# Two transformer blocks on one core: a weight buffer per layer, products moved to the start, and the projection moved one slot on

## The chip, the cores and the metric

The kernel runs on one core of a Trainium2 chip. The metric is the device time of one execution in microseconds (us). A core has engines that run their own instruction streams and meet only at semaphores: PE (TensorE, matmuls), DVE (VectorE), ACT (ScalarE), POOL (GpSimd) and SP (SyncE, which here only issues DMAs).

## The reference

Two conditioned transformer blocks follow each other on x of shape (8, 128, 144). The second has the same form with its own weights.

```python
ada = silu(c) @ W_ada + b_ada
shift_msa, scale_msa, gate_msa, shift_mlp, scale_mlp, gate_mlp = split(ada, 6)
h = layernorm(x) * (1 + scale_msa) + shift_msa
x = x + gate_msa * (attention(h) @ W_proj + b_proj)      # 16 heads of 9 columns
h = layernorm(x) * (1 + scale_mlp) + shift_mlp
x = x + gate_mlp * (gelu(h @ W_fc1 + b_fc1) @ W_fc2 + b_fc2)
```

## The kernel before

One batch element b (128 tokens on 128 partitions) is the unit of work. Products that need more precision than one pass gives are split in a high and a low part; `low_weights` on POOL (L332) makes the low parts of the fc1 and qkv weights from `raw_1` and `raw_q`, after ACT has cast the high parts (`high_weights`, L427). The fc1 weights have one buffer `w1` for both layers.

Each layer l is a row of hand-ordered slots, i from -3 to 9 (LAST = B + 1). Every engine has its own `slot(l, i)` (PE L1028, ACT L511, DVE L720, POOL L388), and the order of the calls in it is the order of the engine's instructions. In slot i, PE does in this order, for n = 8 l + i:

- `transpose_k(i+1)`, `transpose_h` of the norm that is due, `transpose_q(i+1)`, into banks b6, b5, b7;
- `transpose_ot(i-2)` (L949): the attention output of batch i-2 is turned into rows, in bank b4;
- `pair_x(i)` (L897): the first half of the exp scores of batch i-1, interleaved with the second half of the max scores of batch i;
- `qkv(i+2)`; `transpose_o(i-2)` (L960), the normalised output turned back into columns, again in b4; `pair_y(i)` (L908), the other halves;
- `transpose_q2(i)`, `project(i-2)` (L967), and `values(i-1)` (L938) in two halves, each of which waits for the exp of its half.

The other engines serve this. ACT copies out HT (`evac_ht`), Q1T (`evac_q1`), the first exp, the qkv result, oT (`evac_o`, L485), the cast of the next norm (`high_part`, L435), the second exp, Q2T and OT. DVE copies KT (`evac_kt`), divides by the row sums (`normalise`, L684), takes the row maxima (`neg_max`, L668, two per slot) and splits them (`split_max`), scales and shifts an MLP norm (`scale_mlp`, `shift_mlp`), makes the low parts of q and k (`low_qk`), gates the projection (`gate`, L695) and takes the statistics of a later norm. POOL does the reciprocal roots, the attention norms, the low parts of the norms, the weights' products and the first residual (`add_residual`, L384). From slot 5 on the norm in a slot is an MLP norm (`norms`, L198): its `shift_mlp` on DVE precedes `high_part` on ACT, which stands ahead of the second exp in ACT's stream.

Dummy matmuls (`keep_warm`, L814) stand where PE would idle. After slot 9 come the fc1 and fc2 matmuls of the layer, interleaved with slots -3 to -1 of the next.

The waits that hold the order around b4 are these lines: `transpose_ot` waits for `mul_done` (L952), so that the projection in the other columns of b4 has been read, `evac_o` waits for `t5_done` (L486), and `gate` for `proj_done` (L696).

Of the kernel before, what the change touches and what calls it, by code (L numbers as in the profile page):

```python
# [5 lines left out]
def dit_two_blocks(nc, x, cond_t, w_ada, w_qkv, w_proj, w_fc1, w_fc2, marks, out):  # L6
# [7 lines left out]
    F32 = mybir.dt.float32  # L14
# [33 lines left out]
    with ctx:  # L48
# [21 lines left out]
        w1 = sb("w1", [P, 3, MT * P], F32R)  # L70
# [19 lines left out]
        QK = sb("QK", [P, 3, 2, H * HP], F32R)  # L90
# [19 lines left out]
        ada_bank = [fc1_bank[0], b5]  # L110
# [103 lines left out]
        FIRST_NORMS = 3  # L214

# [8 lines left out]
        def _(sp):  # L224
# [70 lines left out]
            for half in range(2):  # L295
                load_ada(1, half)
            store_ada(0)
            load_mod1(0)
            sp.wait_ge(cleared, 3)
            load_fc1(0)  # L300
            load_proj(0)

            for l in range(L):
# [8 lines left out]
                if l + 1 < L:  # L312
                    store_ada(l + 1)
                    load_mod1(l + 1)
                    load_fc1(l + 1)
                    load_proj(l + 1)
# [7 lines left out]
        def _(pool):  # L324
# [7 lines left out]
            def low_weights(l, part, raw, w, n, hi, ready):  # L332

                pieces = [slice(c, min(c + P, n)) for c in range(0, n, P)]
# [11 lines left out]
                else:  # L346
# [3 lines left out]
                    last.then_inc(ready, 1)  # L350
# [37 lines left out]
            def slot(l, i):  # L388
# [19 lines left out]
            nc.gpsimd.memset(V[:].rearrange("p a (h r) -> p (a h) r", r=HP)[:, :, D:D + 1], 1.0)  # L408
            nc.gpsimd.memset(GE[:, :, MT - 1, :], 1.0).then_inc(pool_cleared, 1)
            inv_std(0)  # L410
            low_weights_first()
            for q in range(1, FIRST_NORMS):
                inv_std(q)
                low_part(q)
            pool.wait_ge(const_in, 16)
            for l in range(L):
                for i in range(LAST + 1):
                    slot(l, i)
# [7 lines left out]
        def _(act):  # L426
            def high_weights(part, l, raw, w, n, arrived, hi):  # L427

                act.wait_ge(arrived, 32 * (l + 1))
                if part == 0:  # L430
                    nc.scalar.copy(split_hi[:, 0:n], raw[:, 1, 0:n]).then_inc(hi, 1)
# [15 lines left out]
            def split_qkv(n):  # L447
# [5 lines left out]
                for k, slot in ((0, 0), (1, D)):  # L453
                    src = b5[:, k * C:(k + 1) * C].rearrange("p (h d) -> p h d", d=D)
                    dst = heads(QK[:, n % 3, k, :])[:, :, slot:slot + 2 * D].rearrange("p h (s d) -> p h s d", d=D)
                    nc.scalar.copy(dst, src.unsqueeze(2).broadcast_to([P, H, 2, D]))  # L456
                nc.scalar.copy(heads(V[:, n % 4, :])[:, :, 0:D],  # L457
                               b5[:, 2 * C:3 * C].rearrange("p (h d) -> p h d", d=D)).then_inc(split_done, 1)

# [51 lines left out]
            def slot(l, i):  # L511
                q0, n0 = 2 * B * l, B * l
                for q in transposes(i)[0:1]:
# [8 lines left out]
                if i in (1, 2):  # L522
                    high_weights(i - 1, l, raw_1, w1, MT * P, raw_1_in, w1_hi)
# [4 lines left out]
                if 0 <= i - 1 < B:  # L528
# [3 lines left out]
                if l + 1 < L and i == B - 1:  # L532
                    finish_ada(l + 1)
                if 0 <= i - 2 < B:
# [7 lines left out]
                if 0 <= i < B:  # L542
                    evac_q2(n0 + i)
                if 0 <= i - 1 < B:
# [3 lines left out]
                for q in transposes(i)[1:]:  # L548
                    evac_htm(q0 + q, n0 + q - B)
# [641 lines left out]
```

## Time and profile before

| what | us |
|---|---|
| median of 3 runs (182.6 to 182.85) | 182.78 |
| the profiled execution, its own time | 182.71 |
| its span, first to last instruction | 180.9 |

The profiled execution lies 0.07 below the median and has 1.8 around its span. Each row of a timeline gives the start, the duration, the engine, the line, the operation with the tiles and shapes, and in brackets how long the engine stood idle before it and what ended that. Successive instructions of an engine overlap by a little, so the pitch from start to start is smaller than the duration. The stretches that the rows call slots begin with `transpose_k` (from slot 7 on with `transpose_h`).

### The profile page before, as it was taken

How to read it: one execution, taken by the hardware profiler on the slowest of the kernel's cores; microseconds unless marked ns; L12 is line 12 of the kernel's file. 1: busy time of each engine (PE TensorE's matmuls, PEld its weight loads, DVE VectorE, ACT ScalarE, POOL GpSimd, SP SyncE). 2: the span in 40 equal slices, each digit the busy share in tenths (PEclk: the TensorE clock that was granted, in tenths of full speed). 3: DMA queues.
4: the chain of work that ended last, by engine and by line, in shares of the span. 5: the costliest groups of instructions: out<-in, count | busy, mean ns of one | idle time of the engine just before them, and what ended most of it. 6: DMA issues, size and time to landing. Idle time of an engine off the chain costs nothing.

```text
span 180.9 us, 5081 instructions
## 1 busy us (share of the span) xinstructions
PE 161.5 (89%) x1830; PEld 130.7 (72%) x1830; DVE 119.5 (66%) x327; ACT 116.0 (64%) x247; POOL 99.4 (55%) x274
## 2 busy tenths in 40 slices
PE   7896879999898999888898989999799999889994
PEld 6465667787686767677686978788587777678993
DVE  6669479899797656435145987989977866334222
ACT  3344578897687675764356676987777667764330
POOL 8654356998935639543776354888944325540000
PEclk9999999999999999999999999999999999999999
DMA  5909731233230005037000002330230000000111
GB/s 137 295 30 244 258 77 32 73 98 97 79 95 4 0 25 182 23 85 222 0 0 4 2 0 76 101 101 26 76 100 4 0 4 0 5 0 16 33 36 49
DMA packets 10134, 12.15 MB, mean 67 GB/s; under 512 B 878, under 2 KB 9718, under 8 KB 10110
## 3 DMA queue, kind: packets, MB, share of 16 engines
q1 hardware_dynamic: 9790, 11.76, 21.6%
q8 instruction: 15, 0.25, 0.5%
q10 hardware_dynamic: 320, 0.07, 0.2%
q14 instruction: 9, 0.07, 0.1%
HBM read 11.01 MB, written 0.81 MB: 65 GB/s over the span
## 4 chain that ended last, share of the span: by engine, by line
PE 51%; POOL 18%; DVE 12%; ACT 8%; issue 7%; DMA 1%; POOLq 0%; DVEq 0%; ACTq 0%
PE bank L1006 8%; PE S L988 8%; PE S L876 6%; PE bank L944 6%; DVE nm L672 5%; PE bank L823 4%; PE bank L817 3%; POOL rstd L364 3%; PE bank L971 3%; POOL w L349 2%; POOL w L345 2%; PE bank L844 2%; PE bank L834 2%; PE bank L928 2%; ACT Pr L476 2%
## 5 line engine op out<-in xcount | busy, mean ns | idle before, releaser
L672 DVE TENSOR_REDUCE nm<-S 128x8 f32<-128x1024 f32 x32 | 38.8, 1219 | 1.8 <-PE S L867 1.3
L476 ACT ACTIVATE Pr<-S 128x1024 f32<-128x1024 f32 x32 | 33.0, 1032 | 3.3 <-PE S L876 3.0
L380 POOL TENSOR_TENSOR HS<-hf,HS 128x128 fp32r<-128x128 f32 x29 | 13.4, 463 | 31.1 <-ACT HS L439 31.1
L876 PE MATMUL S<-Q2T,KT 32*128 32x128 f32 x256 | 21.1, 282 | 3.8 <-DVE nm L672 2.6
L876 PEld LDWEIGHTS S<-Q2T,KT 32*128 32x128 f32 x256 | 16.9, 185 | 9.7 <-ACT Pr L476 6.9
L1006 PE MATMUL bank<-w,GE 128*128 128x144 f32 (+1 forms) x160 | 22.7, 290 | 1.0 <-DVE HS L644 0.9
L988 PE MATMUL S<-HTM,w 128*128 128x512 f32 x80 | 23.1, 414 | 0.1
L1006 PEld LDWEIGHTS bank<-w,GE 128*128 128x128 f32 (+1 forms) x160 | 21.1, 190 | 2.1 <-ACT GE L504 1.3
L867 PE MATMUL S<-KT,Q1T 27*128 27x128 f32 x256 | 19.8, 283 | 0.5 <-ACT Q1T L464 0.5
L364 POOL TENSOR_TENSOR rstd<-veps,mhalf 128x1 f32<-128x1 f32 x32 | 17.6, 550 | 2.7
L944 PE MATMUL bank<-Pr,V 128*32 128x128 f32 x512 | 18.1, 277 | 0.3 <-ACT Pr L476 0.2
L823 PE MATMUL bank<-ident_r,HS 128*128 128x128 f32 x96 | 13.9, 254 | 4.1 <-POOL HS L382 2.1
L834 PE MATMUL bank<-wq,HT 128*128 128x432 f32 x64 | 16.5, 379 | 0.4 <-ACT HT L445 0.2
L867 PEld LDWEIGHTS S<-KT,Q1T 27*128 27x128 f32 x256 | 15.6, 185 | 1.1 <-issue 0.9
L363 POOL TENSOR_SCALAR veps<-mv 128x1 f32<-128x1 f32 x32 | 6.8, 212 | 17.4 <-DVE mv L603 15.6
L504 ACT ACTIVATE GE<-S 128x512 f32<-128x512 f32 (+1 forms) x20 | 11.2, 605 | 7.9 <-PE S L988 7.9
L657 DVE TENSOR_TENSOR QK<-bank,QK 128x144 fp32r<-128x144 f32 x32 | 8.3, 302 | 11.5 <-ACT V L457 11.4
L439 ACT CAST HS<-hf 128x144 fp32r<-128x144 f32 x32 | 10.4, 324 | 8.5 <-DVE hf L619 5.2
L988 PEld LDWEIGHTS S<-HTM,w 128*128 128x128 f32 x80 | 13.8, 188 | 2.5 <-ACT GE L504 0.4
L944 PEld LDWEIGHTS bank<-Pr,V 128*32 128x32 f32 x512 | 12.5, 109 | 3.7 <-ACT Pr L476 1.1
L823 PEld LDWEIGHTS bank<-ident_r,HS 128*128 128x128 f32 x96 | 10.0, 140 | 7.0 <-issue 4.2
L456 ACT CAST QK<-bank 128x288 fp32r<-128x288 f32 x32 | 11.2, 407 | 5.7 <-PE bank L834 5.7
(100 smaller groups left out, 336.4 us busy)
## 6 DMA issues: line engine op xcount, KB each, us to landing
MOD<-ada_scratch SPq DMA_DIRECT2D x12, 432.0 KB, 3.6
MOD<-ada_scratch SPq DMA_DIRECT2D x2, 864.0 KB, 6.8
wada<-in_w_ada SPq DMA_DIRECT2D x4, 216.0 KB, 4.2
raw<-in_w_fc SPq DMA_DIRECT2D x2, 288.0 KB
w<-in_w_fc SPq DMA_DIRECT2D x2, 288.0 KB
out_x<-X SPq DMA_DIRECT2D x8, 72.0 KB, 1.6
raw_q<-in_w_qkv SPq DMA_DIRECT2D x2, 216.0 KB
X<-in_x SPq DMA_DIRECT2D x1, 360.0 KB, 4.6
```

The costliest lines, as they stand in the source:

```text
L364: nc.gpsimd.tensor_tensor(rstd[:, q % 2:q % 2 + 1], veps[:, q % 2:q % 2 + 1], mhalf[:], ALU.pow).then_inc(rstd_done, 1)
L380: nc.gpsimd.tensor_tensor(hs[:, LO_A:LO_A + P], h[:, 0:P], hs[:, 0:P].bitcast(F32), ALU.subtract)
L456: nc.scalar.copy(dst, src.unsqueeze(2).broadcast_to([P, H, 2, D]))
L476: nc.scalar.activation(Pr[:, half * HALF:(half + 1) * HALF], S2[:], ACT.Exp, scale=SCALE).then_inc(exp_done[half], 1)
L672: nc.vector.tensor_reduce(nm[:, n % 2, half * H // 2:(half + 1) * H // 2], s1_bank(b, half)[:].rearrange("p (h t) -> p h t", t=T), AX.X, A ...
L823: last = nc.tensor.transpose(b5[:, k * T:(k + 1) * T].bitcast(F32R), HS[:, q % 2, k * P:(k + 1) * P], ident_r[:])
L834: last = nc.tensor.matmul(b5[:, 0:3 * C], HT[:, h, :], wq[:, w, :], start=(k == 0), stop=(k == 3))
L867: last = nc.tensor.matmul(s1_bank(b, half)[:, k * BANK + g * T:k * BANK + (g + 1) * T], Q1T[r, n % 2, c], KT[r, n % 3, c], start=True, sto ...
L876: last = nc.tensor.matmul(S2[:, k * BANK + g * T:k * BANK + (g + 1) * T], KT[r, n % 3, c], Q2T[r, c], start=True, stop=True)
L944: last = nc.tensor.matmul(b7[HP * g:HP * (g + 1), half * T:(half + 1) * T], V[:, n % 4, HP * h - ODD * k:HP * (h + 1) - ODD * k], Pr[:, p ...
L988: last = nc.tensor.matmul(fc1_bank[k % 4], w1[:, w, m * P:(m + 1) * P], HTM[:, g, h, :], start=(s == 0), stop=(s == 3))
L1006: last = nc.tensor.matmul(fc2_bank(l, b)[:, 0:C], GE[0:rows, g, m, c:c + T], w2[0:rows, m, :], start=(m == 0), stop=(m == MT - 1))
```

## The change

- Weights: `w1` gets a buffer per layer. Layer 0's fc1 weights are loaded before the modulation table is stored, their high casts and low products go to the prologue, with two pieces left for slots 1 and 2. Layer 1's are made in slots -2 and -1, the products on DVE in two instructions.
- Prologue: slot 0 of layer 0 is written out by hand on PE, ACT and POOL in another order, and the ada matmuls of layer 1 move there from slot 7.
- The projection of batches 0 to 4 moves to the next slot, behind `qkv`, with its `evac_o`, `gate` and `add_residual`. `transpose_o` moves to the slot's end, `transpose_ot` behind `pair_x`. Batch 5 has an order of its own in slot 7; 6 and 7 stay.
- `transpose_ot` now waits for the copy of the previous batch's output (`o_evac`).
- KT of batches 5 to 7 is copied by ACT, first in its slot. The q and k casts, and `low_qk`, become one instruction each. Some `keep_warm` matmuls go.
- On POOL the qkv weights' products go behind `add_residual`; on DVE `gate` and `normalise` go behind `split_max`.

```diff
-        w1 = sb("w1", [P, 3, MT * P], F32R)
+        w1 = sb("w1", [P, L, 3, MT * P], F32R)
...
+        def k_on_scalar(b):
+            return b > GB
...
@@ SP @@
+            sp.wait_ge(cleared, 3)
+            load_fc1(0)
             store_ada(0)
             load_mod1(0)
-            sp.wait_ge(cleared, 3)
-            load_fc1(0)
             load_proj(0)
+            store_ada(1)
...
@@ POOL slot @@
-                if 2 <= i < 5:
-                    low_weights(l, i - 2, raw_1, w1, MT * P, w1_hi, w1_ready)
+                for q in norms(i):
+                    low_part(q0 + q)
+                if 0 <= i - 3 < B - 3:
+                    add_residual(n - 3, i - 3)
+                if i >= B - 1:
+                    add_residual(n - 2, i - 2)
                 if 6 <= i < 9 and l + 1 < L:
                     low_weights(l + 1, i - 6, raw_q, wq, 3 * C, wq_hi, wq_ready)
-                for q in norms(i):
-                    low_part(q0 + q)
-                if 0 <= i - 2 < B:
-                    add_residual(n - 2, i - 2)
...
@@ ACT slot @@
+                if 0 <= i + 1 < B and k_on_scalar(i + 1):
+                    evac_kt(n0 + i + 1)
                 for q in transposes(i)[0:1]:
...
                 if 0 <= i + 1 < B:
                     evac_q1(n0 + i + 1)
-                if i in (1, 2):
-                    high_weights(i - 1, l, raw_1, w1, MT * P, raw_1_in, w1_hi)
+                if 0 <= i - 3 < B - 3:
+                    evac_o(n0 + i - 3)
+                if l > 0 and i in (-2, -1):
+                    high_weights(i + 2, l, raw_1, w1[:, l, :, :], MT * P, raw_1_in, w1_hi)
...
-                if 0 <= i - 2 < B:
+                if i in (B, LAST):
                     evac_o(n0 + i - 2)
...
                 if 0 <= i < B:
                     evac_q2(n0 + i)
+                if i == B - 1:
+                    evac_o(n0 + i - 2)
+                for q in transposes(i)[1:]:
+                    evac_htm(q0 + q, n0 + q - B)
                 if 0 <= i - 1 < B:
                     evac_ot(n0 + i - 1)
...
@@ DVE slot @@
-                if 0 <= i - 2 < B:
+                if i == LAST:
                     normalise(n - 2)
                 if 0 <= i < B and (l > 0 or i > 0):
                     neg_max(i, n, 1)
...
                     split_max(n)
+                if 0 <= i - 3 < B - 3:
+                    gate(n - 3, i - 3)
+                if 0 <= i - 2 < B - 1:
+                    normalise(n - 2)
                 for q in split_norms(i)[0]:
...
-                if 0 <= i - 2 < B:
+                if i >= B - 1:
                     gate(n - 2, i - 2)
                 for q in norms(i + 1) if i < LAST else [2 * B - 1]:
                     stats(l, q)
+                if l > 0 and i in (-2, -1):
+                    low_weights(l, i + 2)
...
@@ PE @@
             def transpose_q2(b, n):
...
-                if b == 0 or b >= B - 2:
-                    keep_warm(b6, 2)
+                if b >= B - 2:
+                    keep_warm(b6, 1)
...
             def transpose_ot(l, b, n):
                 pe.wait_ge(ot_evac, n + 1)
                 if b > 0:
-                    pe.wait_ge(mul_done, n)
+                    pe.wait_ge(o_evac, n)
+                    pe.wait_ge(mul_done, n if b >= B - 2 else n - 1)
...
@@ PE slot @@
+                if 0 < i < B and (l > 0 or i > 1):
+                    pair_x(i, n)
                 if 0 <= i - 2 < B:
                     transpose_ot(l, i - 2, n - 2)
-                if 0 < i < B:
-                    pair_x(i, n)
...
                     qkv(l, i + 2, q0 + i + 2, n + 2)
+                if 0 <= i - 3 < B - 3:
+                    project(l, i - 3, n - 3)
                 if B - 2 <= i < B:
                     pe.wait_ge(ht_evac, q0 + i + 4)
-                    keep_warm(b5, 3)
-                if l + 1 < L and i == B - 1:
-                    ada_columns(l + 1)
-                if 0 <= i - 2 < B:
+                    keep_warm(b5, 2)
+                if i in (B, LAST):
                     transpose_o(n - 2)
...
-                if 0 <= i - 2 < B:
+                if i in (B, LAST):
                     project(l, i - 2, n - 2)
+                if i == B - 1:
+                    transpose_o(n - 2)
...
                 if 0 <= i - 1 < B:
                     for half in range(2):
                         values(i - 1, n - 1, half)
+                if 0 <= i - 2 < B - 3:
+                    transpose_o(n - 2)
+                if i == B - 1:
+                    project(l, i - 2, n - 2)
```

## Rows read from the trace of the kernel before

**Rows 1.** The page: busy time, share of the span and instructions of each engine.
```profile
PE 161.5 (89%) x1830; PEld 130.7 (72%) x1830; DVE 119.5 (66%) x327; ACT 116.0 (64%) x247; POOL 99.4 (55%) x274
```
**Rows 2.** Chain that ended last, layer 0, slot 4: start, us, what.
```profile
45.46 2.20 POOL w L349 x5
```
**Rows 3.** Busy time by stretch: span, engines, granted clock, DMA share, GB/s.
```profile
28.80:41.01 12.21, 11.71 (x187) 9.72 (x183) 10.65 (x26) 10.64 (x23) 10.49 (x28) 1.00 0.24 76
41.01:61.61 20.60, 18.63 (x282) 15.03 (x278) 17.56 (x43) 15.71 (x33) 13.33 (x39) 1.00 0.19 59
61.61:74.09 12.48, 12.37 (x164) 9.24 (x160) 6.61 (x19) 8.43 (x16) 8.82 (x25) 1.00 0.24 82
111.47:144.29 32.82, 30.33 (x464) 24.72 (x460) 28.18 (x67) 26.07 (x55) 22.49 (x62) 1.00 0.22 66
144.29:155.92 11.63, 11.50 (x147) 8.83 (x144) 6.17 (x19) 7.60 (x14) 5.50 (x17) 1.00 0.01 1
```
**Rows 4.** Timeline of PE, layer 0, slot 3.
```profile
34.95 0.53 PE L844 MATMUL bank<-ident_r,QK 128*128 128x128 f32 x4
...
35.91 0.41 PE L957 MATMUL bank<-consts,OT 128*128 128x128 f32 x2
36.25 0.33 PE L876 MATMUL S<-Q2T,KT 32*128 32x128 f32 x2
...
36.85 1.05 PE L834 MATMUL bank<-wq,HT 128*128 128x432 f32 x4
37.74 0.39 PE L963 MATMUL bank<-consts,o 128*128 128x128 f32 x2
38.37 0.32 PE L876 MATMUL S<-Q2T,KT 32*128 32x128 f32 x2 [0.24 <-DVE nm L672]
...
39.34 0.72 PE L971 MATMUL bank<-wp,oT 128*128 128x144 f32 x4
39.99 1.08 PE L944 MATMUL bank<-Pr,V 128*32 128x128 f32 x32
```
**Rows 5.** Timeline of ACT, layer 0, slot 3.
```profile
35.77 0.48 ACT L445 CAST HT<-bank 128x384 fp32r<-128x384 f32 x1 [0.31 <-PE bank L823]
36.15 0.59 ACT L464 CAST Q1T<-bank 128x512 fp32r<-128x512 f32 x1
36.95 1.03 ACT L476 ACTIVATE Pr<-S 128x1024 f32<-128x1024 f32 x1 [0.21 <-PE S L876]
...
38.69 0.41 ACT L489 COPY oT<-bank 128x256 f32<-128x256 f32 x1
```
**Rows 6.** Timeline of DVE, layer 0, slots 3, 5 and 8.
```profile
36.99 1.22 DVE L672 TENSOR_REDUCE nm<-S 128x8 f32<-128x1024 f32 x1
...
51.80 0.36 DVE L609 SCALAR_TENSOR_TENSOR h1m<-X,mv,MOD 128x144 f32<-128x144 f32 x1
52.20 0.37 DVE L619 SCALAR_TENSOR_TENSOR hf<-h1m,rstd,MOD 128x144 f32<-128x144 f32 x1
...
69.82 0.26 DVE L689 RECIPROCAL rs<-bank 128x16 f32<-128x16 f32 x1 [0.90 <-PE bank L957]
70.11 0.31 DVE L692 TENSOR_TENSOR o<-bank,rs 128x144 f32<-128x144 f32 x1
70.33 0.43 DVE L609 SCALAR_TENSOR_TENSOR h1m<-X,mv,MOD 128x144 f32<-128x144 f32 x1
```
**Rows 7.** Timeline of ACT, layer 0, slot 5.
```profile
52.60 0.31 ACT L439 CAST HS<-hf 128x144 fp32r<-128x144 f32 x1 [0.28 <-DVE hf L619]
52.82 1.02 ACT L476 ACTIVATE Pr<-S 128x1024 f32<-128x1024 f32 x1
```
**Rows 8.** Timelines of DVE and PE: layer 0 prologue and slot 1, layer 1 slot 0.
```profile
18.82 0.69 DVE L666 CAST KT<-bank 128x512 fp32r<-128x512 f32 x1 [0.33 <-PE bank L844]
...
23.99 0.33 PE L876 MATMUL S<-Q2T,KT 32*128 32x128 f32 x2
...
101.53 0.73 PE L817 MATMUL bank<-warm 128*128 128x512 f32 x2
```

More of the change, by code:

```diff
@@ L193, in heads, with plane, both @@
             return ap.rearrange("p (h r) -> p h r", r=HP)
+        def plane(n, k):
+            return QK[:, n % 3, k * (H * HP + 2 * D):k * (H * HP + 2 * D) + H * HP]
+        def both(n, q_at, k_at, columns):
+            step = H * HP + 2 * D + k_at - q_at
+            pair = QK[:, n % 3, q_at:q_at + 2 * step].rearrange("p (k c) -> p k c", k=2)[:, :, 0:H * HP]
+            return pair.rearrange("p k (h r) -> p k h r", r=HP)[:, :, :, 0:columns]
         def by_row(ap):
@@ L312, in _ @@
                 if l + 1 < L:
-                    store_ada(l + 1)
                     load_mod1(l + 1)
@@ L330, in link, with low_weights @@
                 pool.wait_ge(pool_step, steps[0])
-            def low_weights(l, part, raw, w, n, hi, ready):
-                pieces = [slice(c, min(c + P, n)) for c in range(0, n, P)]
+            def low_weights(l, part, raw, w, n, hi, ready, first=0, end=None):
+                pieces = [slice(c, min(c + P, n)) for c in range(0, n, P)][first:end]
                 if part == 0:
@@ L452, in split_qkv, with evac_kt @@
                     act.wait_ge(pv_done[1], n - 3)
[L453 to L456, printed above, removed]
+                src = b5[:, 0:2 * C].rearrange("p (k h d) -> p k h d", d=D, k=2)
+                nc.scalar.copy(both(n, 0, D, 2 * D).rearrange("p k h (s d) -> p k h s d", d=D),
+                               src.unsqueeze(3).broadcast_to([P, 2, H, 2, D]))
                 nc.scalar.copy(heads(V[:, n % 4, :])[:, :, 0:D],
                                b5[:, 2 * C:3 * C].rearrange("p (h d) -> p h d", d=D)).then_inc(split_done, 1)
+            def evac_kt(n):
+                act.wait_ge(tk_done, n + 1)
+                if n >= 3:
+                    act.wait_ge(s2_done[1], n - 2)
+                nc.scalar.copy(KT[:, n % 3, :], b6[:]).then_inc(kt_evac, 1)
             def evac_q1(n):
@@ L573, in _ @@
             high_part(2)
+            high_weights(1, 0, raw_1, w1[:, 0, :, :], MT * P, raw_1_in, w1_hi)
             split_qkv(1)
+            finish_ada(1)
+            evac_q1(1)
+            evac_ht(2, 2)
+            evac_q2(0)
+            split_qkv(2)
+            high_part(3)
             for l in range(L):
-                for i in range(LAST + 1):
+                for i in range(1 if l == 0 else 0, LAST + 1):
                     slot(l, i)
@@ L723, in slot @@
                     residual2(l - 1, i + 4)
-                if 0 <= i + 1 < B and (l > 0 or i > 0):
+                if 0 <= i + 1 < B and not k_on_scalar(i + 1) and (l > 0 or i > 1):
                     evac_kt(n + 1)
@@ L765, in _ @@
                 for k, fill in ((0, 0.0), (1, 1.0)):
-                    last = nc.vector.memset(heads(QK[:, third, k, :])[:, :, MAX_HI:HP].bitcast(F32), fill)
+                    last = nc.vector.memset(heads(plane(third, k))[:, :, MAX_HI:HP].bitcast(F32), fill)
             last.then_inc(dve_cleared, 1)
@@ L1113, in _ @@
             qkv(0, 1, 1, 1)
-            keep_warm(b4, 2)
+            ada_columns(1)
+            keep_warm(b6, 3)
+            transpose_k(0, 1, 1)
+            transpose_q(1, 1)
+            pe.wait_ge(lo_done, 2)
+            transpose_h(2)
+            pe.wait_ge(max_done[1], 1)
+            keep_warm(spare, 2)
+            transpose_q2(0, 0)
+            pair_y(0, 0)
+            qkv(0, 2, 2, 2)
+            pe.wait_ge(ada_ready, L)
+            keep_warm(b4, 3)
             for l in range(L):
-                for i in range(LAST + 1):
+                for i in range(1 if l == 0 else 0, LAST + 1):
                     slot(l, i)
```

89 lines of the change are left out of this document (60 added, 29 removed).

## The prediction

> **What bounds the kernel now.** I read the page first: PE is busy for 89% of the span, DVE, ACT and POOL for 55 to 66% [rows 1]. So PE's order of work counts, and the question in each stage is what PE waits for. The chain of waits shows POOL on the path in slots 3 to 5 of each layer: the fc1 weights' products (2.20 for five) hold back the norm that PE transposes next [rows 2]. Then I read PE's timeline of slot 3, from 34.95 to 41.01, a length of 6.06 [rows 3, 4]. The pitches from start to start are: the three transposes at the slot's head 0.96, attention output 0.34, first pair 0.60, qkv 0.89, back transpose about 0.35 (its 0.39 less overlap), second pair with the Q2 transpose 0.97, projection 0.65, values 1.02 (39.99 to the next slot at 41.01). Their sum is 5.78, so PE waits only some 0.25 in this slot, ahead of the second pair, for the row maximum. A change that moves PE's work inside the slot can gain at most this 0.25 here, and loses whatever new wait it makes.
>
> **The change part by part.** I count from the slot's start, 0.
>
> Slots 3 and 4, the new wait. The first pair now starts at 0.96 and ends at 1.56. Then PE must wait for the copy of the previous batch's output, because both use bank b4. On ACT that copy stands behind HT and Q1T. HT starts at 35.77 - 34.95 = 0.82, Q1T at 1.20; with a pitch of 0.49 (its 0.59 less the 0.10 by which HT overlaps it) the copy starts at 1.69, takes 0.41 and ends at 2.10 [rows 4, 5]. With 0.05 for the semaphore PE goes on at 2.15, not 1.56: 0.59 lost. Then output transpose to 2.49, qkv to 3.38, projection to 4.03, second pair and Q2 to 5.00, first half of the values (0.51) to 5.51. The second half waits for the second exp. That starts 0.70 after its pair (36.95 against 36.25) and takes 1.02 [rows 4, 5, 7]: 4.03 + 0.70 + 1.02 + 0.06 = 5.81, a wait of 0.30, which the projection used to fill. Values to 6.32, back transpose to 6.67. The wait for the maximum goes: DVE's reduction, from about 1.7 for 1.22 [rows 6], is done at 2.9. So slot 3 takes 6.67 for 6.06.
>
> In slots 4 to 6 ACT first copies KT. DVE's price is 0.69 [rows 8]; ACT has no such row, and the nearest is Q1T of the same shape, 0.59, pitch 0.49 [rows 5]. The lower end is no delay (if ACT idles there), the upper 0.69. From 0.57, where the keys' 0.53 end, HT starts at 1.06 for 0.82, so everything is 0.24 later: slot 4 takes 6.91.
>
> Slot 2 has no projection and no such wait: 1.56, output transpose 1.90, qkv 2.79; the maximum lets the second pair go at 3.05, the second exp is some 0.80 behind it, and the end is near 5.79. Slots 2 and 3 take 12.46 for 12.21, +0.25 [rows 3].
>
> Slots 5 and 6, the new chain. From slot 5 on the second exp stands on ACT behind the cast of an MLP norm, which waits for DVE's shift. DVE now does the gate and the normalisation ahead of scale and shift, and the gate waits for the projection. From the projection's end P (0.07 behind its pitch): gate at P + 0.05, reciprocal 0.22 later (the pitch of an operation of that size, 70.11 to 70.33), division 0.29, scale 0.22, shift 0.40, cast 0.40, exp 0.22, its 1.02 and 0.06 [rows 6, 7]: P + 2.88 for the second half of the values. In slot 5 the projection ends at 4.27, P = 4.34, the half starts at 7.22, and 0.51 + 0.35 make 8.08. The extra transpose of a norm lies inside that wait. On top, the statistics of the next MLP norm now need the residual of one slot later, which POOL adds behind a low part that waits for ACT at the end of slot 4. DVE and ACT then start slot 5 late; I take 0.25, between 0 and a whole reduction of 1.22 [rows 6], nearer to 0 because the wait at `transpose_ot` hides most of it. That is 8.3. Slot 6 has no qkv: projection to 3.38, P = 3.45, half at 6.33, end 7.19. Slots 4 to 6: 6.91 + 8.3 + 7.19 = 22.4 for 20.60, +1.8 [rows 3]. What goes there is counted in this: POOL's products, the wait for the next norm's copy, two dummy matmuls.
>
> Slots 7 and 8. Slot 7 has the same chain (P near 2.37, half at 5.25), and at its end batch 5's projection waits for ACT, which copies Q2 (0.49) and the output (0.41) behind the exp: end about 6.7. In layer 0 the ada matmuls leave. Slot 8 stays at about 5.7, but in layer 0 POOL now does the qkv products (about 1.6, four pieces at 2.20 / 5) behind a residual that waits for the late gate, ahead of two reciprocal roots: their shifts, and the exp behind them, come some 0.8 later. So layer 0 takes 13.2 for 12.48, +0.7; layer 1 12.4 for 11.63, +0.75 [rows 3].
>
> Entries. In layer 0 the first pair of slot 1 starts at 23.99. In the new order KT of batch 1 is out at 18.82 + 0.69, the maxima follow about 1 later and take 1.22, so the pair can start near 21.9 [rows 6, 8]. The next norm's transpose is not earlier (POOL's products, ten at 2.20 for five, run ahead of it), which gives back half: -1.0, with bounds 0 and -2.1. In layer 1's slot 0 two dummy matmuls go (0.73 [rows 8], 0.5 in pitch) and the merged casts are worth 0.1 to 0.2: -0.65, bounds 0 and -0.9.
>
> At no cost: layer 1's casts and two DVE products in slots -2 and -1. I bound them by 0 and 2.20 (POOL's price) and take 0, since ACT and DVE wait there for PE's qkv. If that cover is gone, slot 0 comes later by as much. The ada matmuls lie in PE's wait for the keys of batch 1. On SP the fc1 load goes ahead of the ada store, and the modulation table may land later; POOL's ten products hide it, since the table is first read behind them. Without that cover it would cost layer 0's entry its gain. The fill of GE moves to slot 3 behind POOL's residual, off the path.
>
> The clock. In all five stretches the granted clock is 1.00, that is 2.4 GHz, with the dummy matmuls in place [rows 3]. I take no change. The Trainium skill (TensorE: Matmul & The Clock Gate, section "What's actually happening") says that the array is gated to half rate unless recent activity holds it up, which speaks against longer waits with fewer dummy matmuls; by that rule the time is the third rival's, and no row here shows it.
>
> The sum. Slots 2 to 6 take the same in both layers (32.82 in layer 1, 12.21 + 20.60 in layer 0 [rows 3]). Layer 0: -1.0 + 0.25 + 1.8 + 0.7 = +1.75. Layer 1: -0.65 + 0.25 + 1.8 + 0.75 = +2.15. Together +3.9 on 182.71 gives **186.6**; the profiled execution lies 0.07 below the median, which I leave out.
>
> **The rivals.** *The copy of the output is early* (faster). Place: ACT's copy in slots 3 to 6. If it ended before 1.56, as it would if ACT had it ahead of HT, slot 3 would lose 0.59 less, and slots 4 and 5 0.83 less each; slot 6 hardly gains, as its gate then waits for the split of the maximum. That is 2.3 per layer, 4.6 together: 182.0. It decides from the point where the 3.9 are gone, a copy about 0.5 earlier. For it: the copied data are there since the slot before. Against it: ACT's order, with HT tied to PE's transposes at 0.82. With the second-order terms of slots 7 and 8 gone too it would be near 180.5.
>
> *The second exp does not wait* (no change). If scale and shift were done before the second pair, slots 5, 6 and 7 would be shorter by about 1.1, 0.7 and 0.3, that is 4.2 in both layers: 182.4. Against it stands DVE's new order; for it, that the cast waited only 0.28 in slot 5 before [rows 7].
>
> *The clock falls* (slower still). If the granted clock drops to half in one or two slots, PE's 5.78 of work in each doubles, less the waits it has there: +2 to +5, 189 to 191. For it: new waits of 0.6 and 1.1. Against it: 1.00 in every stretch [rows 3].
>
> That the change doesn't do what it says is no rival of weight: the moves stand in the streams.
>
> **How the numbers follow.** Forecast, slower by the new waits: 0.68, own range 183.3 to 188.3 (without the terms of slots 7 and 8 and the late start of slot 5 it is 184.7; with both entries at their better bounds 183.3; with both at 0 it is 188.2). Early copy 0.19, no wait of the exp 0.06, clock 0.07. The range from 181.7 to 189.0 leaves out the better part of the first rival and the worse of the third. About 0.2% is what a measurement of this kernel can tell from no change. Slower 0.68 + 0.07 = 0.75, same 0.06, faster 0.19.
>
> **What would show it.** In the changed profile: a wait of PE at `transpose_ot` in slots 3 to 6, ended by ACT's copy of oT, of 0.6 and 0.8; a wait at the second half of the values ended by ACT's exp, of 0.3 in slots 3 and 4 and about 1 in slots 5 and 6; in slots 5 to 7 the cast on ACT waiting for DVE's shift, and this for the gate. POOL's products gone from the chain. The keys' transpose of slot 2 near 27.9. I am wrong if `transpose_ot` doesn't wait, if slots 3 and 4 are no longer than before, or if slots 2 to 6 of a layer take under 32.8.

## The result, and the profile after

The changed kernel takes 186.68 us (median of 4 executions, 185.87 to 187.54); the kernel before, beside it, 182.81. The ratio is 1.0216 with the interval [1.0141, 1.0291]: slower, as forecast, and the 186.6 of the forecast is 0.1 off. That closeness is partly luck: the terms of the sum were wrong by up to 2.4 us each, and their errors cancel. The median also lies between two pairs: two of the four executions have a granted clock of 0.991 and take 187.4 to 187.5, two have 0.998 or 1.000 and take 185.9 to 186.0, for which the forecast is 0.7 too high. The profiled one, 187.54 with a span of 185.7, is of the first pair; about 1.5 us of it is the clock's. The kernel before varies too: beside the experiments 24 of its 46 executions took 181.9 to 183.0, 10 took 184.8 to 185.2, and 12, at a granted clock of 0.96, took 186.1 to 187.3.

The page of the changed kernel, busy time and the chain's shares:

```profile
PE 161.3 (87%) x1823; PEld 130.3 (70%) x1823; DVE 114.1 (61%) x307; ACT 117.9 (63%) x237; POOL 94.6 (51%) x259
...
PEclk9999999999999999999998799999999999999999
...
PE 56%; DVE 13%; issue 10%; ACT 8%; POOL 7%; DMA 2%; SPq 0%; DVEq 0%; POOLq 0%; ACTq 0%
```

PE does the same work as in [rows 1] but fills 87% of the span instead of 89%: the span grew by PE's waits. DVE and POOL do 5 us less each, and it doesn't help. The clock row, 1.0 throughout before, has a dip in slices 22 and 23.

Busy time by stretch in the changed kernel, the stretches that answer to [rows 3] (length, then PE, PEld, DVE, ACT, POOL, granted clock, DMA share, GB/s):

```profile
28.14:40.19 12.05, 11.14 (x182) 9.11 (x179) 10.18 (x22) 9.93 (x20) 8.90 (x24) 1.00 0.25 77
40.19:61.69 21.50, 17.78 (x278) 14.56 (x277) 15.19 (x39) 16.87 (x35) 9.96 (x30) 1.00 0.30 83
61.69:75.48 13.79, 11.80 (x147) 8.75 (x147) 6.65 (x22) 8.23 (x16) 8.70 (x26) 1.00 0.07 25
114.59:148.14 33.55, 28.94 (x458) 23.66 (x454) 24.89 (x59) 26.34 (x53) 16.13 (x46) 1.00 0.23 65
148.14:160.77 12.63, 11.56 (x148) 8.81 (x147) 6.31 (x21) 7.68 (x15) 5.99 (x18) 1.00 0.01 1
```

Set against [rows 3], the change of each stretch and its term in the forecast:

| stretch | before | after | change | forecast |
|---|---|---|---|---|
| layer 0, up to slot 2 | 28.80 | 28.14 | -0.66 | -1.0 |
| slots 2 and 3 | 12.21 | 12.05 | -0.16 | +0.25 |
| slots 4 to 6 | 20.60 | 21.50 | +0.90 | +1.8 |
| slots 7 and 8 | 12.48 | 13.79 | +1.31 | +0.7 |
| from slot 9 to layer 1's slot 2 | 37.38 | 39.11 | +1.73 | -0.65 |
| layer 1, slots 2 to 6 | 32.82 | 33.55 | +0.73 | +2.05 |
| slots 7 and 8 | 11.63 | 12.63 | +1.00 | +0.75 |
| sum | | | +4.85 | +3.9 |

Slots 2 to 6 cost 1.5 us where 4.1 was forecast, slots 7 and 8 2.3 for 1.45, and the two entries lost 1.1 where a gain of 1.65 was forecast.

PE in slot 3 of layer 0, which answers to [rows 4]:

```profile
33.66 0.44 PE L1035 MATMUL bank<-consts,o 128*128 128x128 f32 x2
33.85 0.54 PE L911 MATMUL bank<-ident_r,QK 128*128 128x128 f32 x4
...
34.92 0.33 PE L943 MATMUL S<-Q2T,KT 32*128 32x128 f32 x2
...
36.02 0.41 PE L1027 MATMUL bank<-consts,OT 128*128 128x128 f32 x2 [0.44 <-issue]
36.19 1.04 PE L901 MATMUL bank<-wq,HT 128*128 128x432 f32 x4
...
38.71 1.36 PE L1011 MATMUL bank<-Pr,V 128*32 128x128 f32 x32
40.00 0.44 PE L1035 MATMUL bank<-consts,o 128*128 128x128 f32 x2
```

The order of ACT in the same slot, which answers to [rows 5]:

```profile
34.68 0.48 ACT L472 CAST HT<-bank 128x384 fp32r<-128x384 f32 x1 [0.51 <-PE bank L890]
35.06 0.59 ACT L496 CAST Q1T<-bank 128x512 fp32r<-128x512 f32 x1
35.54 0.39 ACT L521 COPY oT<-bank 128x256 f32<-128x256 f32 x1
```

The forecast wait is there: PE idles 0.44 ahead of the output transpose (L1027) and goes on at 36.02, when ACT's copy, which ran from 35.54 for 0.39 behind HT and Q1T, has just ended. The row itself names no releaser ("issue"); that it is the copy follows from the times here, and from the run with the copy first, below. In slot 4 the wait is 0.68. The values take 1.36 in place of 1.08 [rows 4]: their second half starts 0.28 late inside the group, the forecast 0.30. PE goes on 2.17 after the slot's start, as reckoned (2.15); the wait is shorter than 0.59 because the first pair starts 1.07 after it, not 0.96. Two terms were too large: the output transpose advances PE by 0.17 (36.02 to 36.19), not 0.34, and the back transpose by 0.19 (33.66 to 33.85), not 0.35. Slot 3 takes 6.34, not 6.67; slot 4 6.58, not 6.91.

DVE and ACT in slot 5 of layer 0, which answer to [rows 6, 7]:

```profile
49.00 0.31 DVE L650 BATCH_NORM_STATS2 bst<-X 128x6 f32<-128x144 f32 x1 [1.68 <-POOL X L399]
49.35 0.18 DVE L651 BATCH_NORM_AGGREGATE mv<-bst 128x2 f32<-128x6 f32 x1
49.45 1.20 DVE L727 TENSOR_REDUCE nm<-S 128x8 f32<-128x1024 f32 x1
...
51.13 0.31 DVE L756 TENSOR_TENSOR tmp<-bank,MOD 128x144 f32<-128x144 f32 x1
```

```profile
52.65 0.31 ACT L466 CAST HS<-hf 128x144 fp32r<-128x144 f32 x1 [1.18 <-DVE hf L667]
52.87 1.02 ACT L508 ACTIVATE Pr<-S 128x1024 f32<-128x1024 f32 x1
```

Here too the chain is the forecast one. DVE stands 1.68 at the statistics for POOL's residual, starts the slot's maximum late, then gates and normalises; ACT's cast waits 1.18 for the shift, and the second exp follows. PE itself waits first for the low halves of q and k, which DVE makes behind the same four operations:

```profile
53.04 0.46 PE L890 MATMUL bank<-ident_r,HS 128*128 128x128 f32 x3 [0.90 <-DVE QK L713]
```

Slot 5 takes 7.94 (8.3 forecast, 7.11 before).

Layer 1's entry is where the forecast failed. POOL, DVE and PE around its slot 0:

```profile
94.11 0.64 POOL L376 TENSOR_SCALAR veps<-mv 128x1 f32<-128x1 f32 x1
...
98.48 0.81 POOL L395 CAST HS<-HS 128x16 fp32r<-128x16 f32 x1
```

```profile
93.80 0.90 DVE L705 SCALAR_TENSOR_TENSOR w<-split_hi,neg_low,raw 128x640 fp32r<-128x640 f32 x1
...
98.43 0.79 DVE L708 TENSOR_TENSOR w<-raw,w 128x640 fp32r<-128x640 f32 x1
```

```profile
98.14 0.54 PE L911 MATMUL bank<-ident_r,QK 128*128 128x128 f32 x4 [0.51 <-DVE QK L713]
99.43 0.42 PE L890 MATMUL bank<-ident_r,HS 128*128 128x128 f32 x3 [0.75 <-POOL HS L395]
...
100.71 1.54 PE L901 MATMUL bank<-wq,HT 128*128 128x432 f32 x4
102.06 2.58 PE L1078 MATMUL bank<-w,GE 128*128 128x144 f32 x10
```

POOL's cast of 16 columns takes 0.81 (0.20 in its other rows), and it ends at 99.29, right behind DVE's product, which ran from 98.43 to 99.22. The 0.64 of `veps` (0.19 elsewhere) ends at 94.75, right behind the other product's end at 94.70. PE waits 0.75 for that cast, and then the granted clock falls; in the stretch from 102 to 104 it is 0.50:

```profile
102.00:104.00 2.00, 2.00 (x10) 1.97 (x10) 1.84 (x4) 1.69 (x4) 0.87 (x4) 0.50 0.00 0
```

At that lower level (1.2 GHz) fc2 takes 2.58; the same ten matmuls take 1.46 a little later, at 105.52.

### The profile page after: what moved, and what is told of

It is laid out like the page before. It is cut to its first block, busy times and chain, and to the rows that moved or that the text cites. A ratio compares the mean times of both kernels' runs of the same rounds, so it can differ in the third digit from the quotient of the medians.

```text
span 185.7 us, 5058 instructions
## 1 busy us (share of the span) xinstructions
PE 161.3 (87%) x1823; PEld 130.3 (70%) x1823; DVE 114.1 (61%) x307; ACT 117.9 (63%) x237; POOL 94.6 (51%) x259
## 4 chain that ended last, share of the span: by engine, by line
PE 56%; DVE 13%; issue 10%; ACT 8%; POOL 7%; DMA 2%; SPq 0%; DVEq 0%; POOLq 0%; ACTq 0%
PE bank L1078 9%; PE S L1060 7%; PE S L943 7%; PE bank L901 6%; PE bank L1011 6%; ACT Pr L508 5%; PE bank L890 4%; PE bank L1043 4%; DVE nm L727 3%; PE bank L911 3%; PE bank L1035 3%; PE bank L923 3%; DMA raw_q<-in_w_qkv 2%; PE bank L1027 2%; PE S L934 2%
## 5 line engine op out<-in xcount | busy, mean ns | idle before, releaser
L1078 PE MATMUL bank<-w,GE 128*128 128x144 f32 (+1 forms) x160 | 23.9, 299 | 1.0 <-DVE HS L692 0.9
L1078 PEld LDWEIGHTS bank<-w,GE 128*128 128x128 f32 (+1 forms) x160 | 22.3, 199 | 2.2 <-ACT GE L538 1.4
L1011 PE MATMUL bank<-Pr,V 128*32 128x128 f32 x512 | 19.9, 278 | 4.1 <-ACT Pr L508 3.8
L376 POOL TENSOR_SCALAR veps<-mv 128x1 f32<-128x1 f32 x32 | 7.3, 227 | 20.7 <-DVE mv L651 19.3
L481 ACT CAST QK<-bank 128x576 fp32r<-128x576 f32 x16 | 10.6, 662 | 7.9 <-PE bank L901 7.6
L650 DVE BATCH_NORM_STATS2 bst<-X 128x6 f32<-128x144 f32 x32 | 9.7, 304 | 8.5 <-POOL X L399 8.4
```

The lines of the kernel that those rows point to most:

```text
L1011: last = nc.tensor.matmul(b7[HP * g:HP * (g + 1), half * T:(half + 1) * T], V[:, n % 4, HP * h - ODD * k:HP * (h + 1) - ODD * k], Pr[:, p ...
L1078: last = nc.tensor.matmul(fc2_bank(l, b)[:, 0:C], GE[0:rows, g, m, c:c + T], w2[0:rows, m, :], start=(m == 0), stop=(m == MT - 1))
```

## The experiments

All kernels are the changed kernel with the edit shown, except where said. Ratios are to the kernel before, run beside them; as its executions differ, the readings go by times, at a like clock. For sizes at an unchanged clock I use 185.9 us and a span of 184.1 for the changed kernel, its executions at 0.998 and 1.000.

**The two halves of the change.** All four engines get the old order of the slots; the weights, the prologue and the merged splits stay, and so do the smaller number of dummy matmuls and, on POOL, the place of the qkv weights' products behind the residual.

```diff
@@ PE slot; the same for evac_o, normalise, gate, add_residual; KT on DVE @@
-                if 0 <= i - 3 < B - 3:
-                    project(l, i - 3, n - 3)
...
-                if i in (B, LAST):
+                if 0 <= i - 2 < B:
                     project(l, i - 2, n - 2)
```

> The changed kernel with the order of the slots as before on all four engines (projection, output transpose, gate, residual and the copies in the slot of their own batch, keys copied by VectorE alone); kept are the fc1 buffer per layer, the products in the prologue and on VectorE, the merged split of q and k, and the new prologue. Theory A (the moved projection costs the slots about 0.75 us in each layer, net of the products that left GpSimd): slots 2 to 6 together, 33.55 us in each layer now, fall to 32.8 or less, and as GpSimd's products are gone from them perhaps to 30.5; the time to 180.5 to 185. Theory B (the slots' order is not at fault; the entry of layer 1 and the clock are): slots 2 to 6 stay over 33.3 us and the time over 186.

Measured: 179.87 us (179.58 to 181.0), ratio 0.9809 [0.9704, 0.9913], span 177.9. Its stretches: slots 2 to 6 and 7 to 8 of layer 0, layer 1's first transpose to slot 2, and the same slots of layer 1.

```profile
28.03:60.23 32.20, 29.64 (x462) 24.30 (x458) 27.78 (x64) 25.69 (x51) 19.06 (x53) 1.00 0.31 94
60.23:72.06 11.83, 11.23 (x146) 8.42 (x142) 6.52 (x20) 7.95 (x15) 8.58 (x27) 1.00 0.01 2
86.44:109.78 23.34, 21.11 (x210) 18.29 (x210) 15.91 (x35) 14.84 (x30) 14.13 (x36) 1.00 0.01 2
109.78:141.30 31.52, 29.45 (x462) 24.38 (x458) 27.39 (x63) 25.24 (x50) 16.73 (x47) 1.00 0.24 69
141.30:152.94 11.64, 11.18 (x145) 8.48 (x141) 6.18 (x19) 7.51 (x14) 5.47 (x18) 1.00 0.01 1
```

Theory A holds, and the change falls in two: what stayed (called weights and prologue from here on) takes 3.0 off the span (177.9 for 180.9), the moved projection puts on 6.2 (184.1 for 177.9). How the 3.0 divide among what stayed no run shows. By slots it is 1.35 and 2.03 in slots 2 to 6 (33.55 less 32.20 and 31.52) and 1.96 and 0.99 in slots 7 and 8. Slots 2 to 6 fell below those of before by 0.6 and 1.3, most likely because POOL's products left them; the moved projection used that up unseen.

**The copy first.** ScalarE's copy of the output opens the slot.

```diff
@@ ACT slot @@
+                if 0 <= i - 3 < B - 3:
+                    evac_o(n0 + i - 3)
                 if 0 <= i + 1 < B and k_on_scalar(i + 1):
                     evac_kt(n0 + i + 1)
...
-                if 0 <= i - 3 < B - 3:
-                    evac_o(n0 + i - 3)
```

> The changed kernel with one step moved on ScalarE: the copy of the transposed output (evac_o, slots 3 to 7) is the first of the slot, ahead of the copies of the keys and of HT. Theory A (TensorE waits at the back transpose of the slot for a copy that stands behind the other copies of ScalarE): its waits there, 0.44 us in slot 3, 0.68 in slot 4, 0.90 in slot 5, 0.67 in slot 6, go to under 0.1; slots 3 and 4 of each layer (6.34 and 6.58) become 5.9 each; slots 5 to 7 gain less, because VectorE holds them; together -1.5 to -3 us, 183.7 to 185.2. Theory B (the copy only changes places: HT, the first queries and the keys come 0.39 us later and the score pair or qkv waits instead): the slots stay within 0.1 us, the time within 0.5 us of 186.7.

Measured: 185.46 us (184.33 to 187.06), 1.0101 [0.9998, 1.0203]; 184.33 at a clock of 1.000, 1.6 below the changed kernel. The median is 0.3 above A's range; at a like clock the gain is A's. The wait at the output transpose is gone. Slot 3 falls to 5.86 and 5.85, as A says, and slot 5 of layer 1, at a granted clock of 1.00, from 7.94 to 7.45. Slot 4 stays at 6.52 and 6.55, as B says; there PE and ACT read:

```profile
45.60 0.64 PE L1011 MATMUL bank<-Pr,V 128*32 128x128 f32 x16 [0.74 <-ACT Pr L508]
```

```profile
44.31 0.31 ACT L466 CAST HS<-hf 128x144 fp32r<-128x144 f32 x1 [0.69 <-POOL hf L388]
```

Slot 4 has two norms, so POOL makes two reciprocal roots ahead of `hf`. In the changed kernel the same cast waited for nothing: the copy's wait had covered POOL. The profiled run also lost about 1.0 in slot 6 of layer 0 (7.99 for 6.98) to a granted clock of 0.64 there.

**Scale and shift first.**

```diff
@@ DVE slot @@
+                for q in split_norms(i)[0]:
+                    if q >= B:
+                        scale_mlp(q0 + q, l, q - B)
+                        shift_mlp(q0 + q, l, q - B)
                 if 0 <= i - 3 < B - 3:
                     gate(n - 3, i - 3)
                 if 0 <= i - 2 < B - 1:
                     normalise(n - 2)
...
```

> The changed kernel with one step moved on VectorE: scale and shift of the next token tile (slots 5 to 7) ahead of gate and normalise. Theory A (in slots 5 to 8 the second exp stands on ScalarE behind the HS cast, which waits for VectorE's shift behind normalise and gate): the idle time ahead of the HS cast, 1.18 to 1.61 us in slots 5 to 7, falls by about the 1.1 us that gate and normalise take; the waits of the values for the second exp (0.50 and 0.64 in slots 6 and 7) go; slots 6 and 7 become 0.4 to 0.7 us shorter each, slot 5 (held by the low halves of q and k, which stay behind all four) by 0 to 0.3: -1.6 to -3.4 us for both layers, 183.3 to 185.1. Theory B (gate comes about 1.1 us later, so the residual and the statistics of the next tile do, and VectorE starts the next slot as much later): slots 5 to 7 within 0.3 us together, the time within 0.7 us of 186.7.

Measured: 191.0 us (190.69 to 191.45), 1.0398 [1.0311, 1.0484], both theories wrong on the total. Slots 5 to 7 do what A says: 7.72, 6.29, 6.12 for 7.94, 6.98, 6.76, 1.55 less, and as much in layer 1. But the edit also reaches slot 8, where two norms go ahead of `normalise` and the shift waits for POOL's root:

```profile
70.59 0.37 DVE L667 SCALAR_TENSOR_TENSOR hf<-h1m,rstd,MOD 128x144 f32<-128x144 f32 x1 [1.55 <-POOL rstd L377]
```

```profile
72.44 0.69 PE L1035 MATMUL bank<-consts,o 128*128 128x128 f32 x2 [3.21 <-DVE o L749]
```

```profile
72.40:78.93 6.53, 6.49 (x50) 4.91 (x51) 0.80 (x3) 1.82 (x4) 2.88 (x10) 0.50 0.00 0
```

PE waits 3.21 for the division, and the rest of the slot runs at a granted clock of 0.50: slot 8 takes 12.07 in layer 0 and 9.18 in layer 1 (7.03 and 5.87). The rule is right for slots 5 to 7 and the edit was too wide.

**The keys on VectorE.** `k_on_scalar` is false for every batch.

> The changed kernel with the keys copied by VectorE in slots 4 to 6 as in the other slots. Theory A (ScalarE's copy of the keys is ahead of the output copy there, and is 0.2 of the wait at the back transpose): slot 4 goes from 6.57 to 6.35 as slot 3 has it; slots 5 and 6, held by VectorE, become 0.2 to 0.6 longer as its 0.6 us copy is added; together within -0.4 and +1 us of the changed kernel at the same clock. Theory B (ScalarE's load alone holds slots 4 to 6): each is 0.2 to 0.6 shorter, -1 to -3 us in both layers.

Measured: 187.66 us (187.02 to 189.34), 1.0238 [1.0157, 1.032]; at a clock of 1.000 187.02, +1.1. Slot 4 takes 6.34 and slot 5 8.42 in layer 0, 8.55 in layer 1; slot 6 stays at 6.97, where A added 0.2 to 0.6. A holds otherwise, with its sum a little over the edge. Moving KT to ACT was a small gain inside the change.

**The residual first.**

```diff
@@ POOL slot @@
+                if 0 <= i - 3 < B - 3:
+                    add_residual(n - 3, i - 3)
                 for q in norms(i):
                     low_part(q0 + q)
-                if 0 <= i - 3 < B - 3:
-                    add_residual(n - 3, i - 3)
```

> The changed kernel with one step moved on GpSimd: in slots 3 to 7 the residual of the moved gate ahead of the low halves of h, so that it doesn't stand behind the second HS cast of slot 4. VectorE's wait for it ahead of the statistics of slot 5 (1.68 us) should end about 1.5 us sooner. Theory A (two waits end together in slot 5: the gate can't start before the projection ends at 51.09 either, which is held by the output copy, and VectorE reaches the gate at 51.09): slot 5 changes by less than 0.25 us, the time by less than 0.6 at the same clock. Theory B (the late statistics alone hold slot 5): slot 5 goes from 7.94 to 6.9 to 7.2 in both layers, -1.5 to -2 us.

Measured: 186.72 us (185.8 to 187.46), 1.0217 [1.0181, 1.0252]. Slot 5 stays at 7.94. DVE in that slot:

```profile
47.27 0.30 DVE L650 BATCH_NORM_STATS2 bst<-X 128x6 f32<-128x144 f32 x1
...
48.61 1.23 DVE L727 TENSOR_REDUCE nm<-S 128x8 f32<-128x1024 f32 x1 [0.82 <-PE S L934]
...
51.15 0.31 DVE L756 TENSOR_TENSOR tmp<-bank,MOD 128x144 f32<-128x144 f32 x1 [0.87 <-PE bank L1043]
```

A holds: the 1.68 is gone from the statistics, and 0.87 of waiting for the projection has come at the gate, which starts at the same place. The late statistics on DVE cost nothing while the copy holds the projection.

**The products' order on GpSimd.**

```diff
@@ POOL slot @@
+                if 6 <= i < 9 and l + 1 < L:
+                    low_weights(l + 1, i - 6, raw_q, wq, 3 * C, wq_hi, wq_ready)
                 for q in norms(i):
                     low_part(q0 + q)
...
-                if 6 <= i < 9 and l + 1 < L:
-                    low_weights(l + 1, i - 6, raw_q, wq, 3 * C, wq_hi, wq_ready)
```

> The changed kernel with one step moved on GpSimd: the products of the next layer's qkv weights (slots 6 to 8 of layer 0) ahead of the low halves of h again, as before the change. Theory A (they stand in the way of the late residuals and of rstd): slot 8 of layer 0 goes from 7.03 to 5.7 to 6.0 us, layer 1 does not change: -1.0 to -1.4 us, 185.3 to 185.7. Theory B (slot 8 is long because the second exp is late as in slots 6 and 7, whatever GpSimd does): slot 8 of layer 0 stays over 6.6 us, the time within 0.4 us of 186.7.

Measured: 185.19 us (184.86 to 186.61), 1.0099 [1.0047, 1.015]. Slot 8 of layer 0 takes 5.86, as A says; seven of the ten executions have a clock of 0.999 or 1.000 and a median of 185.07, 0.8 less. In the changed kernel POOL shows why it took 7.03:

```profile
69.13 0.49 POOL L399 TENSOR_TENSOR X<-X,tmp 128x144 f32<-128x144 f32 x1 [1.60 <-DVE tmp L756]
69.58 1.61 POOL L357 TENSOR_TENSOR wq<-raw_q,split_lo 128x128 fp32r<-128x128 f32 x4
```

The products start behind a residual that waited 1.60 for the late gate, and the roots of two norms start behind them, at 71.26.

**Layer 1's products later.**

```diff
@@ DVE slot @@
-                if l > 0 and i in (-2, -1):
-                    low_weights(l, i + 2)
+                if l > 0 and i in (2, 3):
+                    low_weights(l, i - 2)
```

> The changed kernel with one step moved on VectorE: the two products of layer 1's fc1 weights (0.90 and 0.79 us) stand at the end of slots 2 and 3 of that layer, not in the two steps ahead of its slot 0. Theory A (GpSimd's instructions are stretched while VectorE runs these wide products, and the h transpose waits for them): GpSimd's cast of h's low part ahead of slot 0 takes 0.20 us again (0.81 in the changed kernel), TensorE's wait of 0.75 at that transpose goes, and from layer 1's first h transpose to the key transpose of slot 2 it is 0.4 to 0.8 us less (24.73 in the profile of the changed kernel, of which the clock's fall is part); the time 0.4 to 0.8 us less at an unchanged clock. Theory B (the cast is long for what GpSimd itself does): the cast stays over 0.6 us, the time within 0.3.

Measured: 185.58 us (185.14 to 185.87), 1.0109 [1.0043, 1.0174], clock 0.999 to 1.000 in all four. POOL's cast, over all of its instructions (the three times are the shortest, the median and the longest, in ns), in the changed kernel and then here:

```profile
L395 POOL CAST HS<-HS x29: 192/198/805, 12.0 to 164.9; 128x16 fp32r<-128x16 f32 x29
```

```profile
L395 POOL CAST HS<-HS x29: 193/198/204, 11.6 to 162.4; 128x16 fp32r<-128x16 f32 x29
```

The longest falls from 805 to 204 ns, and the entry, from layer 1's first h transpose to slot 2, takes 22.69 (24.73 with the clock's dip in the changed kernel; 23.34 at 1.00 in the run with the products' order on GpSimd, where the entry is as in the changed kernel). So 0.65 is the contention's (POOL's cast held up while DVE's product runs) and about 1.4 the clock's. Slot 4 gave 0.25 back, with a product at the end of slot 3 (6.82 for 6.57), where a reciprocal root on POOL now meets it and takes 1.18 for 0.55, and the median at a like clock fell by 0.3.

**The same in the old order.** The old order of the slots, with layer 1's products in slots 2 and 3.

> The kernel with the old order of the slots (span 177.9 us, 179.7 in the profiled run) and layer 1's products moved on VectorE as in the run beside it. Theory A (they cost the entry 0.45 us against before, and slots 2 and 3 have room on VectorE for them, as its idle time there is over 0.9 us a slot): 179.0 to 179.5 us, a stretch from layer 1's first h transpose to slot 2 of 22.7 to 23.0 (23.34). Theory B (in the old order VectorE's maxima are on the chain of slots 2 and 3, so each product adds its 0.8 to 0.9 there): 180.3 to 181.5 us.

Measured: 179.48 us (179.03 to 179.74), 0.9776 [0.9712, 0.9839]. The entry takes 22.70, 0.64 less, as A says; slots 2 to 8 of layer 1 take 43.34 for 43.16. Most of the gain stays.

**All moves together.** The edits above, scale and shift first in slots 5 to 7 alone, and two dummy matmuls again in layer 1's slot 0; without the residual.

> The changed kernel with all single moves together: the output copy first on ScalarE, scale and shift ahead of gate and normalise in slots 5 to 7 alone (slot 8 as in the changed kernel), the next layer's qkv products ahead of h's low halves on GpSimd, layer 1's fc1 products in slots 2 and 3, and two filling matmuls in slot 0 of layer 1 as before. Theory A (the moved projection is slow only by these orders): gains of slot 3 (0.5 a layer), slots 5 to 7 (1.5 a layer), slot 8 of layer 0 (1.2) and the entry (0.5) add up, 5 to 6 us against the changed kernel at the same clock (184.1 span): 179.5 to 181. Theory B (each removed wait uncovers one that was beside it, as in slot 4 with the copy first, where the wait at the values took its place): less than half adds up, 183 to 185.

Measured: 181.46 us (180.52 to 181.74), 0.9891 [0.9816, 0.9967]; 180.52 and 181.28 at a clock of 1.000, and 181.65 and 181.74 at 0.991. At a like clock A holds, at its upper edge; the median is 0.5 above it. In the profiled execution 5.4 of the span is back (178.7 for 184.1). In slot 5, still 7.37, DVE now shows one wait, and none at the gate:

```profile
47.99 0.31 DVE L650 BATCH_NORM_STATS2 bst<-X 128x6 f32<-128x144 f32 x1 [1.99 <-POOL X L399]
```

**And the residual first.** The residual as above in slots 3 to 7, layer 1's products in slots 1 and 2.

> The run with all moves (180.5 us in the profiled run, span 178.7), with the residual ahead of the low halves on GpSimd in slots 3 to 7, and layer 1's fc1 products at the end of slots 1 and 2 (slot 4 was 7.11 us there with a product at the end of slot 3, 6.52 in layer 0). Theory A (with the copy first, slot 5 is held only by VectorE's late start behind the residual; its wait of 1.99 us goes): slot 5 falls from 7.37 to 6.5 to 6.9 in both layers and slot 4 of layer 1 to 6.5; 178.4 to 179.3 us, below the old order of the slots (179.0 to 179.7). Theory B (another wait, such as ScalarE's second exp or the low halves of q and k, holds slot 5): slot 5 stays over 7.2, 179.7 to 180.6 us.

Measured: 180.24 us (179.68 to 180.37). The ratio on record, 0.9693 [0.9625, 0.9761], would put the kernel before at 185.9; to its six executions of 182.0 to 182.9 beside this run it is 0.987. Slot 5 falls to 6.90 and 6.88, so what was worth nothing alone is worth 0.5 a layer with the copy out of the way, A's upper edge. The total misses A and lies in B's range, but not for B's reason: slots 6 and 7 of layer 0 rise to 7.17 and 6.61 (6.60 and 6.22), where POOL waits for the gate ahead of the next layer's products:

```profile
57.65 0.49 POOL L399 TENSOR_TENSOR X<-X,tmp 128x144 f32<-128x144 f32 x1 [3.61 <-DVE tmp L756]
58.13 1.36 POOL L350 TENSOR_SCALAR split_lo<-split_hi,consts 128x128 f32<-128x128 f32 x4
```

**The residual first in slot 4 alone**, the rest as in the run before it, beside the old order once more.

> All moves, with the residual ahead of the low halves on GpSimd in slot 4 alone. In the run with it in slots 3 to 7 (180.24 us, span 178.4) slots 6 and 7 of layer 0 were 7.17 and 6.61 us against 6.60 and 6.22 without. Theory A (there the residual holds GpSimd 3.61 us for the gate, the next layer's products of 1.36 us follow it, and the h transpose waits 0.68 us for the low half behind them): slots 6 and 7 of layer 0 go back to 6.6 and 6.2, slot 5 stays at 6.9 in both layers; 1.0 us less, span 177.4, 178.9 to 179.5 us. Theory B (slots 6 and 7 grow because slot 5 is shorter, the work is only passed on): slots 5 to 7 of layer 0 together stay over 20.4 us, 179.8 to 180.4.

> The old order of the slots with layer 1's fc1 products in slots 2 and 3, once more, beside the best order found for the moved projection on the same chip. It had a span of 177.9 us and 179.03 to 179.74 us. Theory A (the moved projection is worth nothing by itself: what it shortens in slots 2 to 4 it gives back in slots 5, 7 and 8): both within 0.4 us of each other. Theory B (moved and with every queue in order it is worth its 1.35 us of shorter slots 2 to 4 and more): the run beside it is over 0.8 us faster than this one.

Measured: 179.06 us (178.87 to 179.28), 0.9812 [0.9792, 0.9831], span 177.2, and 179.04 us (178.62 to 179.29), 0.9805 [0.9783, 0.9828], span 177.5. A holds in both: slots 5 to 7 of layer 0 take 6.88, 6.47 and 6.22. Both kernels beat the kernel before by about 2% and the changed one by 4%. Slots 2 to 6 and 7 to 8 of layer 0, first with the projection moved and then in the old order:

```profile
27.91:59.37 31.46, 28.71 (x457) 23.70 (x454) 24.95 (x59) 26.77 (x54) 19.85 (x55) 1.00 0.24 73
59.37:71.46 12.09, 11.51 (x147) 8.93 (x147) 6.55 (x21) 8.11 (x16) 8.32 (x24) 1.00 0.20 63
```

```profile
28.20:60.38 32.18, 29.66 (x461) 24.31 (x458) 27.74 (x64) 25.68 (x51) 18.98 (x53) 1.00 0.31 94
60.38:72.15 11.77, 11.17 (x146) 8.49 (x142) 6.17 (x19) 7.95 (x15) 8.57 (x27) 1.00 0.01 2
```

In layer 1 the same slots take 31.37 and 12.00 against 31.70 and 11.63, and its entry 22.97 against 22.70. The moved projection, with every queue put in order, wins 0.7 and 0.3 in slots 2 to 6 and loses 0.3 and 0.4 in slots 7 and 8; the rest of the loss, 0.3, is the entry, with the dummy matmuls that the other lacks.

## Why the prediction was right, and where it was not

- **Slots 3 and 4: right in mechanism, too large.** The copy behind HT and Q1T was the new wait, and the copy first took it away. The wait ends where the forecast put it (2.17 after the slot's start, 2.15 forecast). Mis-sized were the two short transposes: the back transpose, "about 0.35", advances PE by 0.19, and the output transpose, put at the pitch of 0.34 that it has in [rows 4], by 0.17. Together that is 0.33, the whole difference in slots 3 and 4.
- **Slots 5 to 7: the right chain.** The cast behind the shift behind gate and normalise is in the rows, and putting scale and shift first gave 1.55 a layer. One wait the forecast did not see: in slot 5 PE waits 0.90 for the low halves of q and k, behind the same four operations on DVE, ahead of the values, and hardly for the exp there.
- **The late start of slot 5, "I take 0.25".** Its reason, that the wait at `transpose_ot` hides most of it, was right for DVE, and even short: the residual first showed that its late statistics cost nothing until the copy was moved too. ACT's late start did cost: the second norm's cast of slot 4 runs at the head of slot 5 (47.36), and PE goes on at `transpose_ot` 2.63 after the slot's start, 0.22 later than in slot 4.
- **Slots 7 and 8 of layer 0: under-sized.** Forecast +0.7, measured +1.31. POOL's products were worth 1.17 in slot 8 (7.03 to 5.86), not 0.8; the wait of the second exp there was the forecast's.
- **"At no cost: layer 1's casts and two DVE products"** failed. The cover named, PE's qkv, covered DVE and not POOL, whose small casts are stretched by DVE's wide products: 0.65. The bound above, 2.20, held.
- **"The clock. I take no change"** failed in two of the four executions: about 1.4 in the profiled one, in layer 1's slot 0, behind the wait of 0.75 for POOL. That this wait brings the fall is not shown. With the products later, which takes it away, all four executions had 0.999 or more; but with the products' order on GpSimd, where it stands, seven of ten had that too, and with all moves, where it is gone, two of four had 0.991. The kernel before, with its dummy matmuls in place, has falls of its own. The third rival saw the kind of loss but not the place, as it looked for it in the slots with the new waits. Nor is 0.2% what a measurement can tell here: the interval of the ratio is 0.75% to either side.
- **The entry of layer 0**, -1.0, measured -0.66.
- **The rivals.** The early copy was priced at 4.6 for both layers; made, it gave 1.6, as slot 4 found POOL next, and slot 5, which gained 0.49 in layer 1, DVE. That the second exp does not wait was priced at 4.2; scale and shift first gave 3.1 in slots 5 to 7.
- **What the sum hid.** POOL's products were netted into slots 4 to 6 and never priced by themselves. The old order of the slots shows what they, with the merged splits, were worth: 0.6 and 1.3 in slots 2 to 6. A forecast by halves would have seen that each is worth having or leaving alone.

## What to carry to other kernels

Price a change that does two things as two kernels: here -3.0 and +6.2 stood behind one +3. When work is moved later on one engine, write down for every in-order queue what then stands ahead of what; here ACT's queue had one instruction in the wrong place, DVE's and POOL's two each, and only with all of them put right was the move even. A wait whose removal gains nothing may be covering another; try it again after the next one is gone.

## What the runs showed of the hardware

A small POOL instruction that starts while a wide DVE instruction with two inputs in SBUF runs ends when the DVE one ends: 0.81 for 0.20 and 0.64 for 0.19, each ending 0.05 to 0.07 behind the product. It shows as a longer POOL instruction, not as a wait. The Trainium skill (SBUF — State Buffer, section "SBUF: two separate sides") says that VectorE with two SBUF inputs and a GpSimd instruction that reads SBUF share a port pair that is locked: the one that starts first has it for its whole instruction, and the other is blocked. The trace agrees, but for a POOL cast at 93.82, which took its usual 0.20 though its row starts 0.02 behind the product's; by that rule the forecast's zero for the products needed a reason on POOL's side too.

The granted clock fell to 0.50 in layer 1's slot 0 though PE was never idle there for more than 0.75 at a time; from 98 to 100, shortly ahead of the fall, PE was busy for 1.11 of 2.00:

```profile
98.00:100.00 2.00, 1.11 (x11) 1.00 (x11) 1.79 (x5) 0.91 (x3) 1.83 (x5) 1.00 0.00 0
```

It fell in some executions of a kernel and not in others. What decides between them no run here shows.
